# A decoder layer on one core: six elementwise operations per item change from GpSimd to VectorE

## The chip, the cores and the metric

The kernel runs on 1 core of one Trainium2 chip. The metric is device time in microseconds (us) from the first to the last instruction of the program, with what lies around it. Engines are named as in the profile: PE is TensorE (matrix multiply), DVE is VectorE, ACT is ScalarE, POOL is GpSimd, and SP is the engine whose queue issues the DMAs.

## The reference, cut to what matters

The input is x, 16 sequences of 128 tokens of 256 channels, and a context of the same shape. Three layers follow one another, each with a residual:

```python
x = x + _L0_attn_ref(_layernorm(x), ...)                                   # time mix, then channel mix
x = x + _L0_xattn_ref(16, 128, 256, w, u, _layernorm(x), ctx_2048)         # a recurrence over the 128 tokens
x = x + _L0_ffn_ref(_layernorm(x), w_router, wg, wu, wd, sg, su, sd)       # 8 routed experts, top 2, and 2 shared
```

Of the first layer two products matter here: a = e2 * v, divided by b = e1 * bb + e2 (the time mix), and the residual sum behind it. Of the second the recurrence matters, with y = (A * p + E * vt) / (A * q + E) for each token, where p and q are running sums of E2 * vt and E2. The third layer routes every token to two of eight experts by the top two of sigmoid scores.

## The kernel before, in words

**Items and passes.** The 16 sequences are taken two at a time: 8 items of 256 tokens. The work of an item is cut into four stages, known by the first letters of the names: `t_` (time mix), `c_` (channel mix), `d_` (the recurrence, the last layernorm and the router's logits; its first statistics already run at the end of the pass of the channel mix), and the pieces `p_hi`/`p_lo` that split the experts' weights into two float16 halves. A software pipeline of 11 passes ("slots", numbered 0 to 10 here) runs all of them: in a pass `s`, a step written with offset `o` in an engine's list works on item `s - o`. Passes 0 to 3 and 8 to 10 are written out, passes 4 to 7 are two rounds of a loop of two passes. An item's steps are so spread over four passes, with offsets 0 to 3.

**What sets the order.** Each engine has a hand-written list of `(offset, step)`, given to `slots` (lines 249 to 267). The engine runs its steps in that order in each pass, and each step waits on semaphores for what it needs (`wait_ge`, `after`). Nothing is reordered: a step that waits holds all that stands behind it in its engine's list. In passes 9 and 10 the lists also hold the first shared-expert blocks (`gate`, `h_low`, `take_y` on DVE; `gate_up`, `turn_h`, `down` on PE; `silu`, `h_high` on ACT).

**Steps that the change and the prediction name.**
- `t_wkv` (POOL, L484): a times the inverse exponential; `t_g` (DVE, L775) gates the result, PE's `t_o` projects it, `t_x1` (DVE, L779) adds the residual.
- `d_e2v` (POOL, L497) and `d_ev` (POOL, L502): products of exponentials with the context. `d_sp` (DVE, L861) scans the first; `d_nd` (DVE, L878) adds the second. `d_sq` (DVE, L855) scans without either.
- `d_y` (POOL, L506): numerator times the reciprocal that `d_rden` (DVE, L882) gives. PE's `d_yT` turns it; `d_x3` (DVE, L887) adds it to the residual; `d_st4` takes its statistics and `d_xf` (DVE, L729) normalises.
- `d_xlo` (POOL, L515): the low float16 half of the normalised, transposed tokens. It needs PE's transposes of `xf` and then ACT's `d_xfT` (L648, L650).
- `c_xs` (POOL, L491): the residual that `c_x2` (DVE, L813) adds to `c_z` (DVE, L808). Behind them DVE runs `d_stats`, `c_diff` (L734) and, in the next pass of the lists, `d_hn` (L729), which waits for POOL's `d_rs`, PE's router logits and `d_xlo`.
- Tiny steps of POOL that stay: `t_rs`, `c_rs`, `d_rs`, `d_rs4`, powers of 128x2 numbers behind the statistics.

On DVE the scan `d_o` (L830) is the first step of a pass that nothing of the change touches directly; a pass is measured here from one `d_o` to the next.

**SP.** The list of SP (lines 363 to 367) issues a pass's loads and stores in order. `load_residual_x` loads the next `xres` once `c_xs` of the item before is done; behind it stand `store_x3`, `store_pair(0)`, `load_raw(0)`, `store_xf`, `store_pair(1)`, `load_raw(1)`, and then the next pass with `load_x_item` (`xin`), which `t_stats` needs.

**After the passes.** The router on DVE, the scatter of rows by indirect DMA on POOL, the routed experts, and the last shared expert follow; they aren't touched.

Of the kernel before, what the change touches and what calls it, by code (L numbers as in the profile page):

```python
# [29 lines left out]
ALU = mybir.AluOpType  # L30
# [5 lines left out]
HC = H // P  # L36
NS = 2
# [46 lines left out]
def build(nc, x, ctx, vecs, attn_w, expert_w, router_w, out):  # L84
    with ExitStack() as held:
        S = {n: held.enter_context(nc.semaphore(n)) for n in SEMS}
# [16 lines left out]
        def kept(name, shape, dt=F32):  # L103
            return sb(held, name, shape, dt)
# [10 lines left out]
        x_pairs = kept("x_pairs", [P, TILES, 2, H], F16)  # L115
# [14 lines left out]
        with ExitStack() as ph1:  # L130
            def p1(name, shape, dt=F32):
                return sb(ph1, name, shape, dt)
# [4 lines left out]
            D = dict(  # L137
                ex=p1("d_ext", [P, 5, HC * NS, T]), e2v=p1("d_e2vt", [P, HC * NS, T]),
                pq=p1("d_pqt", [P, 2, HC * NS, T + 1]), nd=p1("d_ndt", [P, 2, HC * NS, T]),
                o=p1("d_ot", [P, HC * NS, T + 1]), dd=p1("d_ddt", [P, HC * NS, T]), kT=p1("d_kTt", [P, HC * NS, T]),  # L140
                hn=p1("d_hnt", [P, W2H]), x3=p1("x3", tokmaj), xf=p1("xf", tokmaj),
                st=p1("d_st", [P, NS, 6]), mv=p1("d_mvt", [P, NS, 2]), r=p1("d_rr", [P, 2, NS]),
                st4=p1("d_st4", [P, NS, 6]), mv4=p1("d_mv4t", [P, NS, 2]), r4=p1("d_r4", [P, 2, NS]))
            x2 = [p1(f"x2_{k}", tokmaj) for k in range(2)]
            ctxin = p1("ctxin", [P, HC * NS, T])
# [9 lines left out]
            xres = p1("xres", tokmaj)  # L155
            F = dict(
                st=p1("t_st", [P, NS, 6]), mv=p1("t_mvt", [P, NS, 2]), r=p1("t_rr", [P, 5, NS]),
                xn=p1("t_xnt", tokmaj), hn=p1("t_hnt", tokmaj), hT=p1("t_hTt", padded), d=p1("t_d", chan),
                mixv=p1("t_mv_", chan), mixr=p1("t_mr_", chan), mixk=p1("t_mk_", chan), th=p1("t_th", chan),
                e=p1("t_et", chan), ei=p1("t_ei", chan), a=p1("t_at", chan),  # L160
                g=p1("t_g", chan), x1=[p1(f"x1_{k}", tokmaj) for k in range(2)])
            C = dict(
                st=p1("c_st", [P, NS, 6]), mv=p1("c_mvt", [P, NS, 2]), r=p1("c_rr", [P, 2, NS]),
                xs=p1("c_xst", tokmaj), hn=p1("c_hnt", tokmaj), hT=p1("c_hTt", padded), d=p1("c_d", chan),
                mixk=p1("c_mk_", chan), mixr=p1("c_mr_", chan),
                s=p1("c_st_", [P, FC, TOK]), tc=p1("c_tc", tokmaj), x2=x2)
# [55 lines left out]
        def after(eng, sem, i, per=1):  # L222

            if isinstance(i, int) and i <= 0:
                return
            eng.wait_ge(sem, i * per)
# [22 lines left out]
        def slots(eng, order):  # L249

            def slot(s, k):
                for offset, step, *args in order:
                    if args:
                        if isinstance(s, int) and s == offset:
                            step(*args)
                    elif not isinstance(s, int) or 0 <= s - offset < ITEMS:
                        step(s - offset if offset else s, (k - offset) % 2)  # L260
            for s in range(4):
                slot(s, s % 2)
            with eng.Fori(2, ITEMS // 2) as pair_of_slots:
                slot(pair_of_slots * 2, 0)
                slot(pair_of_slots * 2 + 1, 1)
            for s in range(ITEMS, SLOTS):
                slot(s, s % 2)
# [156 lines left out]
        def _(pool):  # L424
# [52 lines left out]
                wait_apart(pool, (S["d_mv4"], i + 1), (S["d_xf"], i))  # L477
                rsqrt(D["mv4"][:, :, 1], D["r4"], S["d_rs4_chain"], S["d_rs4"], i)

            def t_wkv(i, k):  # L480

                pool.wait_ge(S["t_a"], i + 1)
                pool.wait_ge(S["t_einv"], i + 1)
                nc.gpsimd.tensor_tensor(F["a"][:], F["a"][:], F["ei"][:], ALU.mult).then_inc(S["t_wkv"], 1)  # L484

            def c_xs(i, k):

                pool.wait_ge(S["t_x1"], i + 1)
                pool.wait_ge(S["xres_in"], 16 * i + 16)
                after(pool, S["c_x2"], i)  # L490
                nc.gpsimd.tensor_tensor(C["xs"][:], xres[:], F["x1"][k][:], ALU.add).then_inc(S["c_xs"], 1)  # L491

            def d_e2v(i, k):
                pool.wait_ge(S["d_exp2"], i + 1)
                pool.wait_ge(S["ctx_in"], 16 * i + 16)
                after(pool, S["d_sp"], i)
                nc.gpsimd.tensor_tensor(D["e2v"][:], D["ex"][:, 2], ctxin[:], ALU.mult).then_inc(S["d_e2v"], 1)  # L497

            def d_ev(i, k):
                pool.wait_ge(S["d_exp1"], i + 1)  # L500
                after(pool, S["d_nd"], i)
                nc.gpsimd.tensor_tensor(D["ex"][:, 0], D["ex"][:, 1], ctxin[:], ALU.mult).then_inc(S["d_ev"], 1)  # L502

            def d_y(i, k):
                pool.wait_ge(S["d_rden"], i + 1)
                nc.gpsimd.tensor_tensor(D["nd"][:, 0], D["nd"][:, 0], D["nd"][:, 1], ALU.mult).then_inc(S["d_y"], 1)  # L506

            def d_xlo(i, k):

                pool.wait_ge(S["d_xfT"], i + 1)  # L510
                pool.wait_ge(S["d_xhi"], i + 1)
                high = x_pairs[:, bass.ds(i * NS, NS), 0, :].rearrange("p n (c t) -> p n c t", c=HC)
                low = x_pairs[:, bass.ds(i * NS, NS), 1, :].rearrange("p n (c t) -> p n c t", c=HC)
                for n in range(NS):
                    last = nc.gpsimd.tensor_tensor(low[:, n], D["hn"][:].rearrange("p (c n t) -> p n c t", c=HC, n=NS)[:, n], high[:, n], ALU.subtract)  # L515
                last.then_inc(S["d_xlo"], 1)

            slots(pool, [(1, t_wkv), (3, d_e2v), (0, t_rs), (3, d_ev), (1, c_rs), (2, c_xs),
                         (3, d_y), (3, d_rs4), (3, d_xlo), (2, d_rs)])


            pool.wait_ge(S["zero_out"], 16 * ITEMS)
            pool.wait_ge(S["r_rows"], 1)
            for g in range(TILES // GROUP):
                k = g % 2
# [21 lines left out]
            with pool.Fori(1, TILES // 2) as pair_of_tiles:  # L547
                t = pair_of_tiles * 2
# [160 lines left out]
        def _(dve):  # L709
            v = nc.vector  # L710
# [26 lines left out]
            def mix(dst, hT, d, name, ready):  # L737

                for c in range(HC):
                    last = v.scalar_tensor_tensor(dst[:, c, :].rearrange("p (n t) -> p n t", n=NS), d[:, c, :].rearrange("p (n t) -> p n t", n=NS),  # L740
                                                  V[name][c], hT[:, c, :, 0:T], ALU.mult, ALU.add)
                last.then_inc(ready, 1)
# [14 lines left out]
            def t_mix(n):  # L757
                def step(i, k):
                    dve.wait_ge(S["t_diff"], i + 1)
                    after(dve, S["t_" + n], i)  # L760
                    mix(F["mix" + n], F["hT"], F["d"], "tm_m" + n, S["t_mix" + n])
                return step
# [178 lines left out]
            def p_lo(j):  # L941
                def step(i, k):
                    dve.wait_ge(S["p_hi"][j], i + 1)
                    v.tensor_tensor(pair[j][:, 1, :], raw[j][:], pair[j][:, 0, :], ALU.subtract).then_inc(S["p_lo"][j], 1)  # L944
                return step

            slots(dve, [(3, d_hn), (3, p_lo(2)), (10, gate, 0), (2, c_mixk), (2, c_mixr), (3, d_o), (10, h_low, 0), (3, d_arg),
                        (10, gate, 1), (3, d_dd), (1, p_lo(3)), (1, t_a), (10, h_low, 1), (3, d_sq), (10, gate, 2), (10, take_y, 0, 0),
                        (0, t_stats), (1, t_g), (3, d_sp), (3, d_ap), (10, h_low, 2), (10, gate, 3), (10, take_y, 1, 1),
                        (1, t_x1), (0, t_xn), (1, c_stats), (3, d_nd), (1, c_hn), (3, d_rden), (10, h_low, 3), (10, gate, 4),  # L950
                        (1, p_lo(0)), (0, t_diff), (10, take_y, 2, 0), (0, t_mix("k")), (0, t_mix("v")), (3, d_x3), (3, d_st4), (2, p_lo(1)),
                        (10, h_low, 4), (10, take_y, 3, 1), (0, t_mix("r")), (3, d_xf), (2, c_z), (10, gate, 5), (2, c_x2),
                        (2, d_stats), (1, c_diff)])


            n = [0]
# [122 lines left out]
            with dve.Fori(1, TILES // 2 - 1) as pair_of_tiles:  # L1079
                for k in range(2):  # L1080
                    t = pair_of_tiles * 2 + k
# [281 lines left out]
```

## Time and profile before

| what | value |
| --- | --- |
| time, median of 3 runs | 775.91 us (775.74 to 776.71) |
| the profiled execution's own time | 778.27 us |
| its span | 776.5 us |
| DVE busy | 500.1 us (64% of the span) |
| PE busy | 650.3 us (84%) |
| POOL busy | 195.6 us (25%) |
| passes 0 to 10 | up to about 389 us of the span |

The profile is one execution. Busy time says how long instructions of an engine ran; the idle time before an instruction is shown with what ended it. A mean over the whole span mixes two stages: the passes, and the experts behind them. So the views that are cut to a stretch (the timeline of an engine, groups of instructions of a window) say more here than the shares.

### The profile page before, as it was taken

Reading aid. Unit: us, or ns where it says so; the run is one execution under the profiler, and the core shown is the slowest. Engines: PE = TensorE matmul, PEld = TensorE weight load, DVE = VectorE, ACT = ScalarE, POOL = GpSimd, SP = SyncE. Lnnn points to the kernel's source line nnn. Section 1 sums busy time; section 2 is a strip of 40 time slices with the busy share of each in tenths; the row PEclk is TensorE's granted clock in tenths of the full one; section 3 lists DMA queues with packets and bytes.
Section 4 is the critical chain, followed back from the end, with each engine's and each line's share of the span. In section 5 each row is a group of like instructions: output and inputs, shape, how many; then the busy total and the mean of one; then the engine's idle time right before and its main releaser. Section 6 shows DMA issues by size and latency. Waiting matters only on the chain. (4 is left out here: it accounts for less than half of the span.)

```text
span 776.5 us, 13467 instructions
## 1 busy us (share of the span) xinstructions
PE 650.3 (84%) x3836; PEld 483.3 (62%) x3837; DVE 500.1 (64%) x956; ACT 291.2 (37%) x506; POOL 195.6 (25%) x262
## 2 busy tenths in 40 slices
PE   3595876867776777697989979999999999999995
PEld 2384665655655666474657656666776676667664
DVE  3659888888988987876785434444444444446665
ACT  3356354363526262525232323333333333332321
POOL 2231425253433423331107700000000000024433
PEclk9799899988888987798999999999999999999998
DMA  6367264644545261823879611111111111124434
GB/s 242 134 249 235 78 232 124 228 128 167 174 157 184 79 210 48 321 73 134 321 269 404 239 55 55 42 41 54 41 41 54 41 47 48 35 69 143 126 111 115
DMA packets 55472, 107.68 MB, mean 139 GB/s; under 512 B 5648, under 2 KB 35088, under 8 KB 55056
## 3 DMA queue, kind: packets, MB, share of 16 engines
q1 hardware_dynamic: 52368, 98.87, 37.7%
q0 software_dynamic: 3072, 8.39, 3.4%
q8 instruction: 19, 0.31, 0.2%
q14 instruction: 13, 0.11, 0.0%
HBM read 64.64 MB, written 42.60 MB: 138 GB/s over the span
## 5 line engine op out<-in xcount | busy, mean ns | idle before, releaser
L915 DVE TENSOR_TENSOR m_hlo<-psum,m_hhi 128x640 f16<-128x640 f32 x71 | 58.4, 823 | 98.3 <-ACT m_hhi L683 98.2
L683 ACT ACTIVATE m_hhi<-psum 128x640 f16<-128x640 f32 x71 | 50.0, 704 | 136.7 <-PE psum L1241 136.7
L1211 PE MATMUL psum<-W,m_hhi 128*128 (+1 forms) x355 | 96.8, 273 | 3.8 <-DVE m_hlo L915 3.8
L1212 PE MATMUL psum<-W,m_hhi 128*128 (+1 forms) x355 | 96.8, 273 | 0.0
L1213 PE MATMUL psum<-W,m_hlo 128*128 (+1 forms) x355 | 96.8, 273 | 0.0
L909 DVE TENSOR_TENSOR m_h<-m_sg,psum 128x512 f32<-128x512 f32 x71 | 48.7, 686 | 60.9 <-PE psum L1213 58.1
L1211 PE MATMUL psum<-W,m_xhi 128*128 x234 | 80.7, 345 | 1.3 <-issue 1.3
L1212 PE MATMUL psum<-W,m_xhi 128*128 x234 | 80.6, 345 | 0.0
L1213 PE MATMUL psum<-W,m_xlo 128*128 x234 | 80.6, 344 | 0.0
L539 POOL COPY m_ix<-slot_ix 128x1 uint32 (+1 forms) x32 | 4.9, 180 | 267.8 <-DMA results<-m_y 242.7
L1106 PE MATMUL psum<-c_mk_,aw 128*128 128x256 f32 x256 | 63.5, 405 | 4.2 <-ACT c_st_ L614 3.2
L1211 PE MATMUL psum<-W,x_pairs 128*128 128x512 f16 (+1 forms) x192 | 67.0, 349 | 0.0
L1212 PE MATMUL psum<-W,x_pairs 128*128 128x512 f16 (+1 forms) x192 | 66.9, 349 | 0.0
L1213 PE MATMUL psum<-W,x_pairs 128*128 128x512 f16 (+1 forms) x192 | 66.7, 348 | 0.0
L1114 PE MATMUL psum<-aw,c_st_ 128*128 128x256 f32 x256 | 62.1, 400 | 0.0
L1106 PEld LDWEIGHTS psum<-c_mk_,aw 128*128 128x128 f32 x256 | 53.3, 209 | 13.7 <-issue 4.9
L1241 PE MATMUL psum<-ident_sb,m_h 128*128 128x128 f32 x355 | 51.8, 278 | 6.8 <-DVE m_h L911 5.4
L1114 PEld LDWEIGHTS psum<-aw,c_st_ 128*128 128x128 f32 x256 | 51.4, 203 | 7.5
L674 ACT ACTIVATE m_sg<-psum 128x512 f32<-128x512 f32 x71 | 42.4, 597 | 33.4 <-PE psum L1213 33.4
L676 ACT ACTIVATE m_sg<-psum 128x128 f32<-128x128 f32 x71 | 19.7, 278 | 93.4 <-PE psum L1213 93.4
L1114 PE MATMUL psum<-aw,t_g 128*128 128x256 f32 x64 | 25.5, 567 | 34.9 <-DVE t_g L775 34.9
L944 DVE TENSOR_TENSOR pair<-raw,pair 128x1200 f16<-128x1200 f32 x32 | 44.3, 1385 | 6.2 <-ACT pair L661 6.2
(179 smaller groups left out, 1262.1 us busy)
## 6 DMA issues: line engine op xcount, KB each, us to landing
raw<-expert_w SPq DMA_DIRECT2D x32, 600.0 KB, 5.4
pairs<-pair SPq DMA_DIRECT2D x32, 600.0 KB, 3.8
W<-pairs SPq DMA_DIRECT2D x10, 1920.0 KB, 8.7
results<-m_y SPq DMA_DIRECT2D x55, 128.0 KB, 1.7
rows<-zeros SPq DMA_DIRECT2D x8, 640.0 KB, 6.5
m_x<-rows SPq DMA_DIRECT2D x39, 128.0 KB, 2.1
xin<-x SPq DMA_DIRECT2D x8, 256.0 KB, 5.5
aw<-attn_w SPq DMA_DIRECT2D x2, 1024.0 KB, 7.6
```

The source lines that it names most:

```text
L674: act_fn(M["sg"][:, 0:512], pG, ACT.Silu).then_inc(S["b_silu"], 1)
L676: act_fn(M["sg"][:, 512:INNER], pGU[:, 0:128], ACT.Silu).then_inc(S["b_silu"], 1)
L683: act_fn(M["hhi"][:], pH, ACT.Identity).then_inc(S["b_hhi"], 1)
L909: v.tensor_tensor(M["h"][:, 0:512], M["sg"][:, 0:512], pU, ALU.mult).then_inc(S["b_h"], 1)
L915: v.tensor_tensor(M["hlo"][:], pH, M["hhi"][:], ALU.subtract).then_inc(S["b_hlo"], 1)
L944: v.tensor_tensor(pair[j][:, 1, :], raw[j][:], pair[j][:, 0, :], ALU.subtract).then_inc(S["p_lo"][j], 1)
L1106: last = pe.matmul(ps[:, m * TOK:(m + 1) * TOK], w[:, c, o * P:(o + 1) * P], src[:, c, :], start=(c == 0), stop=(c == HC - 1))
L1114: last = pe.matmul(ps[:, n * H:(n + 1) * H], src[:, c, n * P:(n + 1) * P], w[:, c, :], start=(c == 0), stop=(c == inputs - 1))
L1211: pe.matmul(ps, x_of(0, c), w_of(0, c), start=(c == 0), stop=False)
L1212: pe.matmul(ps, x_of(0, c), w_of(1, c), start=False, stop=False)
L1213: last = pe.matmul(ps, x_of(1, c), w_of(0, c), start=False, stop=(c == inputs - 1))
L1241: last = pe.transpose(pH[:, c * P:(c + 1) * P], M["h"][:, c * P:(c + 1) * P], ident[:])
```

## The change

The six steps `t_wkv`, `c_xs`, `d_e2v`, `d_ev`, `d_y` and `d_xlo` are written with the same operands and waits, on DVE in place of POOL, and stand in DVE's list each just ahead of the step that needs its result (`d_xlo` and `c_xs` between `d_xf` and `c_z`).

```diff
-            slots(pool, [(1, t_wkv), (3, d_e2v), (0, t_rs), (3, d_ev), (1, c_rs), (2, c_xs),
-                         (3, d_y), (3, d_rs4), (3, d_xlo), (2, d_rs)])
+            slots(pool, [(0, t_rs), (1, c_rs), (3, d_rs4), (2, d_rs)])
...
+            def d_xlo(i, k):
+
+                dve.wait_ge(S["d_xfT"], i + 1)
+                dve.wait_ge(S["d_xhi"], i + 1)
...
-                        (0, t_stats), (1, t_g), (3, d_sp), (3, d_ap), (10, h_low, 2), (10, gate, 3), (10, take_y, 1, 1),
-                        (1, t_x1), (0, t_xn), (1, c_stats), (3, d_nd), (1, c_hn), (3, d_rden), (10, h_low, 3), (10, gate, 4),
+                        (0, t_stats), (1, t_wkv), (1, t_g), (3, d_e2v), (3, d_sp), (3, d_ap), (10, h_low, 2), (10, gate, 3), (10, take_y, 1, 1),
+                        (1, t_x1), (0, t_xn), (1, c_stats), (3, d_ev), (3, d_nd), (1, c_hn), (3, d_rden), (3, d_y), (10, h_low, 3), (10, gate, 4),
                         (1, p_lo(0)), (0, t_diff), (10, take_y, 2, 0), (0, t_mix("k")), (0, t_mix("v")), (3, d_x3), (3, d_st4), (2, p_lo(1)),
-                        (10, h_low, 4), (10, take_y, 3, 1), (0, t_mix("r")), (3, d_xf), (2, c_z), (10, gate, 5), (2, c_x2),
+                        (10, h_low, 4), (10, take_y, 3, 1), (0, t_mix("r")), (3, d_xf), (3, d_xlo), (2, c_xs), (2, c_z), (10, gate, 5), (2, c_x2),
                         (2, d_stats), (1, c_diff)])
```

How the rows of DVE's program move, at three places (t_at is `t_wkv`'s tile, d_pqt that of the two scans, d_ndt numerator and denominator). In the loop of passes 4 to 7, from the statistics of x to the residual `t_x1`, before:

```order
L724 BN_AGGR t_mvt<-t_st 128x2 x2
L775 SCALAR_TENSOR_TENSOR t_g<-t_th,t_at 128x512
L861 SCALAR_TENSOR_TENSOR d_pqt<-d_ext,d_e2vt 128x128 x4
L871 TENSOR_TENSOR d_ndt<-d_pqt,d_ext 128x512 x2
L779 SCALAR_TENSOR_TENSOR x_0<-psum,t_xnt 128x512
L729 TENSOR_SCALAR t_xnt<-xin,t_mvt,t_rr 128x256 x2
```

and with the change:

```order
L685 BN_AGGR t_mvt<-t_st 128x2 x2
L912 TENSOR_TENSOR t_at<-t_at,t_ei 128x512
L736 SCALAR_TENSOR_TENSOR t_g<-t_th,t_at 128x512
L925 TENSOR_TENSOR d_e2vt<-d_ext,ctxin 128x512
L822 SCALAR_TENSOR_TENSOR d_pqt<-d_ext,d_e2vt 128x128 x4
L832 TENSOR_TENSOR d_ndt<-d_pqt,d_ext 128x512 x2
L740 SCALAR_TENSOR_TENSOR x_0<-psum,t_xnt 128x512
```

`t_wkv` now stands directly ahead of `t_g`, and `d_e2v` between `t_g` and `d_sp`, which hence also lies ahead of `t_x1`.

The end of the same pass of the loop, from `d_xf` on (xf, x_pairs of `d_xlo`, c_xst of `c_xs`, c_tc of `c_z`), before:

```order
L729 TENSOR_SCALAR xf<-x,d_mv4t,d_r 128x256 x2
L808 SCALAR_TENSOR_TENSOR c_tc<-c_tc,psum 128x512
L813 SCALAR_TENSOR_TENSOR x_1<-c_tc,c_xst 128x512
L720 BN_STATS d_st<-x_1 128x6 x2
L724 BN_AGGR d_mvt<-d_st 128x2 x2
L734 TENSOR_TENSOR c_d<-c_hTt 128x512
```

and with the change:

```order
L690 TENSOR_SCALAR xf<-x,d_mv4t,d_r 128x256 x2
L943 ISA
L943 REGISTER_ALU
L943 TENSOR_TENSOR x_pairs<-d_hnt,x_pairs 128x256
L943 ISA
L943 TENSOR_TENSOR x_pairs<-d_hnt,x_pairs 128x256
L917 ISA
L919 TENSOR_TENSOR c_xst<-xres,x_1 128x512
L769 SCALAR_TENSOR_TENSOR c_tc<-c_tc,psum 128x512
L774 SCALAR_TENSOR_TENSOR x_1<-c_tc,c_xst 128x512
```

The two halves of `d_xlo`, with register work for their address, come directly behind `d_xf`, then `c_xs`; all that stood behind `d_xf` now stands behind them.

In pass 10, where the shared-expert blocks are woven in (m_y of `take_y`, m_hlo of `h_low(3)`), before:

```order
L920 COPY m_y<-psum 128x256
L878 TENSOR_TENSOR d_ndt<-d_ndt,d_ext 128x1024
L882 RECIPROCAL d_ndt<-d_ndt 128x512
L915 TENSOR_TENSOR m_hlo<-psum,m_hhi 128x640
L909 TENSOR_TENSOR m_h<-m_sg,psum 128x512
```

and with the change:

```order
L881 COPY m_y<-psum 128x256
L930 TENSOR_TENSOR d_ext<-d_ext,ctxin 128x512
L839 TENSOR_TENSOR d_ndt<-d_ndt,d_ext 128x1024
L843 RECIPROCAL d_ndt<-d_ndt 128x512
L934 TENSOR_TENSOR d_ndt<-d_ndt 128x512
L876 TENSOR_TENSOR m_hlo<-psum,m_hhi 128x640
L870 TENSOR_TENSOR m_h<-m_sg,psum 128x512
```

`d_ev` and `d_y` now both lie ahead of `h_low(3)`.

## Rows read from the trace of the kernel before

**Rows 1.** The page: its first line; over 40 slices DVE's busy tenths, and the transfers' rate.

```profile
span 776.5 us, 13467 instructions
...
DVE  3659888888988987876785434444444444446665
...
GB/s 242 134 249 235 78 232 124 228 128 167 174 157 184 79 210 48 321 73 134 321 269 404 239 55 55 42 41 54 41 41 54 41 47 48 35 69 143 126 111 115
```

**Rows 2.** POOL, groups by line: tiles, shapes, count | busy us, mean ns | idle before, releasers.

```profile
L497 POOL TENSOR_TENSOR d_e2vt<-d_ext,ctxin 128x512 f32<-128x512 f32 x8 | 11.0, 1374 | 21.9 <-ACT d_ext L641 21.9
L484 POOL TENSOR_TENSOR t_at<-t_at,t_ei 128x512 f32<-128x512 f32 x8 | 10.4, 1305 | 85.0 <-DVE t_at L768 85.0
```

**Rows 3.** DVE's timeline of pass 4: start us, length us, instruction, idle before and releaser.

```profile
110.12 1.36 DVE L830 TENSOR_TENSOR_SCAN d_ot<-vec,d_kTt 128x128 f32<-128x128 f32 x4
...
113.71 1.40 DVE L944 TENSOR_TENSOR pair<-raw,pair 128x1200 f16<-128x1200 f32 x1
...
115.62 3.42 DVE L855 TENSOR_TENSOR_SCAN d_pqt<-d_ext 128x128 f32<-128x128 f32 x4
118.96 0.72 DVE L720 BATCH_NORM_STATS2 t_st<-xin 128x6 f32<-128x256 f32 x2
...
124.40 0.69 DVE L779 SCALAR_TENSOR_TENSOR x<-psum,t_xnt 128x512 f32<-128x512 f32 x1 [1.03 <-PE psum L1114]
...
128.97 1.67 DVE L729 TENSOR_SCALAR c_hnt<-x,c_mvt,c_rr 128x256 f32<-128x256 f32 x2 [0.86 <-POOL c_rr L448]
...
135.08 1.74 DVE L734 TENSOR_TENSOR t_d<-t_hTt 128x512 f32<-128x512 f32 x1
...
142.60 0.73 DVE L729 TENSOR_SCALAR xf<-x,d_mv4t,d_r 128x256 f32<-128x256 f32 x2 [0.20 <-POOL d_r L448]
143.25 0.68 DVE L808 SCALAR_TENSOR_TENSOR c_tc<-c_tc,psum 128x512 f32<-128x512 f32 x1
143.97 0.69 DVE L813 SCALAR_TENSOR_TENSOR x<-c_tc,c_xst 128x512 f32<-128x512 f32 x1
...
145.59 0.25 DVE L724 BATCH_NORM_AGGREGATE d_mvt<-d_st 128x2 f32<-128x6 f32 x2
...
148.34 0.73 DVE L729 TENSOR_SCALAR d_hnt<-x,d_mvt,d_rr 128x256 f32<-128x256 f32 x2 [0.86 <-POOL d_rr L448]
...
151.89 1.36 DVE L830 TENSOR_TENSOR_SCAN d_ot<-vec,d_kTt 128x128 f32<-128x128 f32 x4
```

**Rows 4.** ACT's timeline of pass 4, the second copy of the turned xf.

```profile
144.74 0.60 ACT L650 ACTIVATE d_hnt<-psum 128x512 f32<-128x512 f32 x1
```

**Rows 5.** DVE's timeline of passes 3 to 9, single rows.

```profile
68.23 1.36 DVE L830 TENSOR_TENSOR_SCAN d_ot<-vec,d_kTt 128x128 f32<-128x128 f32 x4
...
278.43 0.74 DVE L729 TENSOR_SCALAR d_hnt<-x,d_mvt,d_rr 128x256 f32<-128x256 f32 x2 [2.18 <-PE psum L1196]
...
282.58 1.36 DVE L830 TENSOR_TENSOR_SCAN d_ot<-vec,d_kTt 128x128 f32<-128x128 f32 x4
...
288.09 4.44 DVE L855 TENSOR_TENSOR_SCAN d_pqt<-d_ext 128x128 f32<-128x128 f32 x4
...
309.20 0.69 DVE L887 TENSOR_TENSOR x<-x,psum 128x512 f32<-128x512 f32 x1 [2.17 <-PE psum L1185]
...
316.85 0.25 DVE L724 BATCH_NORM_AGGREGATE d_mvt<-d_st 128x2 f32<-128x6 f32 x2 [0.55 <-DVE d_st L720]
...
318.65 0.73 DVE L729 TENSOR_SCALAR d_hnt<-x,d_mvt,d_rr 128x256 f32<-128x256 f32 x2 [0.86 <-POOL d_rr L448]
...
322.20 1.36 DVE L830 TENSOR_TENSOR_SCAN d_ot<-vec,d_kTt 128x128 f32<-128x128 f32 x4
```

**Rows 6.** PE's timeline of pass 10, the first product of `down(3)`.

```profile
379.23 0.28 PE L1211 MATMUL psum<-W,m_hhi 128*128 128x256 f16 x1 [0.80 <-DVE m_hlo L915]
```

**Rows 7.** SP's timeline of pass 4, the loads of the residual and of the next x.

```profile
130.37 0.34 SPq L296 DMA_DIRECT2D xres<-x  x1
...
145.62 1.17 SPq L292 DMA_DIRECT2D xin<-x  x1
```

More of the change, by code:

```diff
@@ L478, in d_rs4 @@
                 rsqrt(D["mv4"][:, :, 1], D["r4"], S["d_rs4_chain"], S["d_rs4"], i)
[L480 to L516, printed above, removed]
-            slots(pool, [(1, t_wkv), (3, d_e2v), (0, t_rs), (3, d_ev), (1, c_rs), (2, c_xs),
-                         (3, d_y), (3, d_rs4), (3, d_xlo), (2, d_rs)])
+            slots(pool, [(0, t_rs), (1, c_rs), (3, d_rs4), (2, d_rs)])
             pool.wait_ge(S["zero_out"], 16 * ITEMS)
@@ L945, in p_lo, with t_wkv, c_xs @@
                 return step
+            def t_wkv(i, k):
+                dve.wait_ge(S["t_a"], i + 1)
+                dve.wait_ge(S["t_einv"], i + 1)
+                v.tensor_tensor(F["a"][:], F["a"][:], F["ei"][:], ALU.mult).then_inc(S["t_wkv"], 1)
+            def c_xs(i, k):
+                dve.wait_ge(S["t_x1"], i + 1)
+                dve.wait_ge(S["xres_in"], 16 * i + 16)
+                after(dve, S["c_x2"], i)
+                v.tensor_tensor(C["xs"][:], xres[:], F["x1"][k][:], ALU.add).then_inc(S["c_xs"], 1)
@@ new lines, in d_e2v, with d_ev @@
+            def d_e2v(i, k):
+                dve.wait_ge(S["d_exp2"], i + 1)
+                dve.wait_ge(S["ctx_in"], 16 * i + 16)
+                after(dve, S["d_sp"], i)
+                v.tensor_tensor(D["e2v"][:], D["ex"][:, 2], ctxin[:], ALU.mult).then_inc(S["d_e2v"], 1)
+            def d_ev(i, k):
+                dve.wait_ge(S["d_exp1"], i + 1)
+                after(dve, S["d_nd"], i)
+                v.tensor_tensor(D["ex"][:, 0], D["ex"][:, 1], ctxin[:], ALU.mult).then_inc(S["d_ev"], 1)
@@ new lines, in d_y @@
+            def d_y(i, k):
+                dve.wait_ge(S["d_rden"], i + 1)
+                v.tensor_tensor(D["nd"][:, 0], D["nd"][:, 0], D["nd"][:, 1], ALU.mult).then_inc(S["d_y"], 1)
+            def d_xlo(i, k):
+                dve.wait_ge(S["d_xfT"], i + 1)
+                dve.wait_ge(S["d_xhi"], i + 1)
+                high = x_pairs[:, bass.ds(i * NS, NS), 0, :].rearrange("p n (c t) -> p n c t", c=HC)
+                low = x_pairs[:, bass.ds(i * NS, NS), 1, :].rearrange("p n (c t) -> p n c t", c=HC)
+                for n in range(NS):
+                    last = v.tensor_tensor(low[:, n], D["hn"][:].rearrange("p (c n t) -> p n c t", c=HC, n=NS)[:, n], high[:, n], ALU.subtract)
+                last.then_inc(S["d_xlo"], 1)
```

## The prediction

> **What bounds the kernel now.** I read the page first. DVE's busy tenths stand at 8 or 9 in most of the slices of the passes, and at 4 behind them [rows 1]: only the passes, the first half of the span, can gain or lose, and there DVE sets the pace. The reader should next look at DVE's timeline of one pass, and ask of every row whether it is longer than the same shape elsewhere, and what it waited for. Pass 4 lasts 151.89 - 110.12 = 41.77 us from scan to scan [rows 3]. Two kinds of loss stand in it. One is stretched rows: the four scans of `d_sq` take 3.42 us, those of `d_o`, of the same shape, 1.36; `c_hn` takes 1.67 us, `d_hn` of the same shape 0.73; `t_diff` takes 1.74 us, where a sum of two 128x512 tiles takes 0.69 [rows 3]. Each stretched row lies beside one or two of POOL's 128x512 products (the first two of an item take 1.31 and 1.37 us [rows 2]). The other loss is waits: 1.03 us for PE's `t_o`, 0.86 for POOL's `c_rs`, 0.20, and 0.86 for `d_rs` [rows 3]; in pass 7 `d_hn` even waits 2.18 us for PE's logits [rows 5].
>
> **A row against a rule.** On the price of sharing, the row says: under 1.31 + 1.37 = 2.68 us of POOL's work `d_sq` grew by 3.42 - 1.36 = 2.06 us [rows 2, 3], about 1.03 per product. The Trainium skill ("SBUF — State Buffer", section "Who interferes with whom") says that the port pair that DVE and GpSimd share is an exclusive lock, so that the second instruction fully blocks. By that alone the refund on `d_sq` would be 2.68 us and not 2.06, some 0.6 us more a pass and 4 us over six passes; the measured stretch is used.
>
> **The change, part by part, on pass 4.** Durations are of the profiled execution (778.27 us, 1.8 around its span of 776.5 [rows 1]; the median is 775.91). No moved operation was seen on DVE. Five are 128x512 in float32: the nearest row is `c_x2`, 0.69 us, 0.72 from the start of `c_z` when it hangs on the step just before [rows 3]. I take 0.72 where the next step needs the result, 0.65 for `c_xs`, and bound both by 0.6 and 0.8. The two halves of `d_xlo` (128x256, float16 out) I put between 0.5 and 0.75 us by `p_lo`'s 1.40 for 1200 elements and `d_hn`'s 0.73 for two halves [rows 3], and take 0.6.
>
> 1. `d_sq` without company: -2.06.
> 2. `t_wkv` ahead of `t_g`: +0.72. So `t_g`, and PE's `t_o` behind it, come 1.34 us earlier.
> 3. `d_e2v` ahead of `d_sp`: +0.72. It is hidden: DVE waited 1.03 us for `t_o` at `t_x1` anyway. `t_x1` moves with `t_o` by -1.34; DVE is ready at -0.62 - 1.03, so 0.31 us of wait is left.
> 4. `d_ev` ahead of `d_nd`: +0.72. It lies in the wait for `c_rs`, but `d_nd` still runs between the two tiny steps of `c_rs`, the second of which then starts late, as now. The wait of 0.86 could vanish or stay; I take 0.60, near the row, since the same neighbour is there. `c_hn` starts at -1.34 + 0.72 - 0.26 = -0.88.
> 5. `c_hn` alone: -0.94. `d_y`: +0.69. `t_diff` alone: -1.05. PE gets `d_y` earlier, and `d_x3` doesn't wait in this pass. `d_xf` ends at -0.88 - 0.94 + 0.69 - 1.05 = -2.18, that is 31.03 us after the scan where it ended 33.21 after it.
> 6. `d_xlo` waits. Its data are ready at 144.74 + 0.60 = 145.34, which is 2.01 us behind the end of `d_xf` (142.60 + 0.73) [rows 3, 4]. With some 0.2 for the address registers DVE stands still for 2.2 us. Before, `c_z`, `c_x2` and the statistics filled this time.
> 7. `d_xlo` and `c_xs`: +1.25. From `c_z` to the end of the statistics as before, 145.84 - 143.25 = 2.59. From there to `d_hn` by way of POOL's `d_rs` 318.65 - 317.10 = 1.55, as in pass 8, where nothing of POOL stood in between [rows 5]. From `d_hn` to the next scan 151.89 - 148.34 = 3.55.
>
> The new pass is 31.03 + 2.2 + 1.25 + 2.59 + 1.55 + 3.55 = 42.2 us, 0.4 more than the old one: what the port gives back by `d_xf` (2.18) is spent in the tail (11.1 us after `d_xf` in place of 8.56).
>
> **The sum.** Passes 3 to 7 take 282.58 - 68.23 = 214.35 us [rows 5], 42.87 on average, because in the later ones `d_hn` waits longer for PE. With the change `d_rs` comes after PE there too, so that wait is gone; I take 42.2 plus 0.2 for a somewhat later PE, 5 x 42.4 = 212.0: -2.35. Pass 8: `d_sq` stood beside three products (4.44 us), refund 3.08; `t_wkv` and `d_e2v` +1.44; again `t_x1` follows `t_g`, so -2.36 there; `d_ev` with the wait +0.46, `c_hn` -0.94, `d_y` +0.69, and the 2.17 us that `d_x3` waited for PE's turn of `d_y` go [rows 5]: -4.2 at `d_x3` as the chain of PE allows. Its tail grows as in pass 4, by 2.6, and by 0.3 more since it had fewer waits: -1.3. Pass 2 has `t_wkv` and `c_xs` and keeps its waits for PE and ACT: +1.3. In pass 9 PE's and ACT's channel mix sets the time of `d_x3`, so the refund is lost; of the tail's growth `d_hn` hands on some 0.8. In pass 10 PE already waits 0.80 us for `h_low(3)` [rows 6]; `d_e2v`, `d_ev` and `d_y` now stand ahead of it (2.1 us), less some 0.3 that the scan gives back before ACT's `silu` is met: +1.85 (bounds 0 and 2.9). What follows (router, scatter, experts) hangs on the end of pass 10 and moves with it.
>
> +1.3 - 2.35 - 1.3 + 0.8 + 1.85 = +0.3 us: 776.2 on the median. 0.2% (1.55 us) is about what a measurement of this kernel can tell from no change, so this is "no change". The bounds of steps 4, 6 and 7 are worth about 1 us a pass either way, but not all at once.
>
> **The rivals.**
> - **Faster, the second step of `c_rs` gets through.** If it runs between `d_ev` and `d_nd`, the 0.60 of step 4 goes, in six passes -3.6, and if PE's `t_o` is a little quicker so do the 0.31 of step 3 in five, -1.5: 776.2 - 5.1 = 771.1. For it: with its products gone POOL has an idle port more often. Against: now too `d_nd` runs ahead of `c_hn`, and it waits 0.86 [rows 3]. 0.30 for times over 0.2% faster.
> - **Slower, the queue of SP.** `xres` was issued 20 us into the pass, `xin` 15 us later [rows 7]. `load_residual_x` waits for `c_xs`, which moves to about 34 us; it and the seven transfers behind it, with `xin` last, are then issued in one burst: by their shapes four of 0.61 MB and four of 0.26, 3.5 MB. At 321 GB/s, the fullest slices of the passes [rows 1], `xin` lands some 11 us after (an estimate), 3 to 4 us into the next pass; `t_stats` needs it at 118.96 - 110.12 = 8.8 now, 6.8 after the change [rows 3]. It decides when `xin` is over 3 us later than that. Priced at 1.5 us in five passes: +7.5, 783.7. 0.08.
> - **Slower, a longer stall at `d_xlo`.** PE idles longer ahead of the turn of `xf`. If the turn and ACT's copy take half a microsecond more in five passes, as PE's late logits in pass 7 hint, 2.5 us: 778.7. It decides from 0.3 us a pass on. 0.19.
> - **Slower, nothing is given back.** DVE is the fullest engine of the passes, and gets 4 x 0.72 + 0.65 + 0.6 = 4.1 us more an item: 8 x 4.1 = 33 us, 809, if the stretched rows had another cause than POOL. Against it: `d_sq` grows with the number of products beside it, 3.42 with two and 4.44 with three [rows 3, 5]. 0.03. The Trainium skill ("Perfetto Trace Analysis", "Optimizing Scalar/DVE Operations") advises for a saturated DVE to move work off it, which would speak for this case; it adds that between GpSimd and DVE this might not help, as they share a port. By that addition, the trace agrees.
> - That the change doesn't do what it says is excluded: the program's rows show the six steps on DVE.
>
> **How the numbers follow.** The forecast, within 0.2%, gets 0.40; faster 0.30; slower 0.08 + 0.19 + 0.03 = 0.30. The range leaves out the price of the queue and the case without refund, and one in ten below: 770.8 to 780.5.
>
> **What would show it.** In the new profile: `d_sq` at 1.4 us, `c_hn` 0.73, `t_diff` 0.7; a new wait of DVE on ACT ahead of L943 of about 2.2 us a pass (16 us over 8 items); no wait of `d_hn` for PE's logits; a wait of 0.3 to 0.9 at `c_hn`; passes 3 to 7 of 41.5 to 43 us, more equal than before; POOL's tiny steps only. Wrong, if DVE waits for `xin`, if `c_hn` doesn't wait at all, or if DVE's stall at `d_xlo` is under 1.5 us.

## The result and the profile after

The change made the kernel slower: 793.51 us, median of 4 runs (793.2 to 793.9), against 776.09 us (775.74 to 776.71, 4 runs) for the kernel before on the same chip. The ratio is 1.0217, with a 95% interval of 1.0201 to 1.0233. Forecast were 776.2 us, and 780.5 at most. The profiled execution took 793.34 us; its page answers to [rows 1]:

```profile
span 791.6 us, 13467 instructions
...
PE 658.0 (83%) x3836; PEld 488.9 (62%) x3837; DVE 500.8 (63%) x1012; ACT 291.8 (37%) x506; POOL 130.1 (16%) x206
...
DVE  3659969698887969776877334444444444446665
```

The medians lie 17.4 us apart. The profiled execution of the kernel before was 2.2 us above its median, so the traces show 15.1 us of this: the span is 15.1 us longer, while DVE's busy time is 500.8 us against 500.1. The time is not in DVE's work. DVE's tenths in the passes have become uneven: sixes and sevens stand where eights stood.

Passes 3 to 7 cut out by windows show the same. The columns are start and end, length, busy time (and count) of PE, PEld, DVE, ACT and POOL, granted clock of PE, share of the DMA engines, and GB/s. Before:

```profile
68.23:282.58 214.35, 155.82 (x665) 129.97 (x664) 187.64 (x336) 98.99 (x156) 83.35 (x95) 0.87 0.49 160
```

After:

```profile
68.42:296.11 227.69, 161.97 (x665) 134.38 (x664) 185.74 (x371) 99.50 (x156) 40.99 (x60) 0.81 0.46 153
```

DVE works 1.90 us less and idles 15.24 us more. The groups of its instructions over the passes tell why the work is equal: the first three rows are what shrank, the next is the first of what came, `t_wkv` (`d_ev` takes 5.3 us too, `c_xs`, `d_e2v` and `d_y` 5.5 each), the last is one of the halves of `d_xlo` (the other takes 3.0 us as well).

```profile
L816 DVE TENSOR_TENSOR_SCAN d_pqt<-d_ext 128x128 f32<-128x128 f32 x32 | 10.9, 402 | 0.3 <-ACT d_ext L602 0.3
...
L690 DVE TENSOR_SCALAR c_hnt<-x,c_mvt,c_rr 128x256 f32<-128x256 f32 x16 | 5.9, 409 | 5.9 <-POOL c_rr L448 5.9
...
L695 DVE TENSOR_TENSOR t_d<-t_hTt 128x512 f32<-128x512 f32 x8 | 5.5, 685 | 3.3 <-ACT t_hTt L523 3.3
...
L912 DVE TENSOR_TENSOR t_at<-t_at,t_ei 128x512 f32<-128x512 f32 x8 | 5.3, 659 | 0.0
...
L943 DVE TENSOR_TENSOR x_pairs<-d_hnt,x_pairs 128x256 f32 x8 | 3.0, 422 | 10.3 <-ACT d_hnt L611 10.3
```

Before, the first three groups were these:

```profile
L855 DVE TENSOR_TENSOR_SCAN d_pqt<-d_ext 128x128 f32<-128x128 f32 x32 | 26.3, 883 | 0.3 <-ACT d_ext L641 0.3
...
L729 DVE TENSOR_SCALAR c_hnt<-x,c_mvt,c_rr 128x256 f32<-128x256 f32 x16 | 12.4, 815 | 7.6 <-POOL c_rr L448 7.6
...
L734 DVE TENSOR_TENSOR t_d<-t_hTt 128x512 f32<-128x512 f32 x8 | 10.8, 1344 | 3.3 <-ACT t_hTt L562 3.3
```

They shrank from 26.3 + 12.4 + 10.8 = 49.5 us to 10.9 + 5.9 + 5.5 = 22.3, so 27.2 us were given back. The six steps brought 5.3 + 5.5 + 5.5 + 5.3 + 5.5 + 3.0 + 3.0 = 33.1 us. The exchange is nearly even, and the rival "nothing is given back" is out.

Now DVE's timeline of pass 4, which answers to [rows 3]:

```profile
114.50 1.36 DVE L791 TENSOR_TENSOR_SCAN d_ot<-vec,d_kTt 128x128 f32<-128x128 f32 x4
...
120.01 1.36 DVE L816 TENSOR_TENSOR_SCAN d_pqt<-d_ext 128x128 f32<-128x128 f32 x4
...
132.35 0.73 DVE L690 TENSOR_SCALAR c_hnt<-x,c_mvt,c_rr 128x256 f32<-128x256 f32 x2 [0.58 <-POOL c_rr L448]
...
144.76 0.73 DVE L690 TENSOR_SCALAR xf<-x,d_mv4t,d_r 128x256 f32<-128x256 f32 x2 [0.19 <-POOL d_r L448]
148.23 0.76 DVE L943 TENSOR_TENSOR x_pairs<-d_hnt,x_pairs 128x256 f32 x2 [2.74 <-ACT d_hnt L611]
...
149.51 0.68 DVE L769 SCALAR_TENSOR_TENSOR c_tc<-c_tc,psum 128x512 f32<-128x512 f32 x1
...
151.86 0.25 DVE L685 BATCH_NORM_AGGREGATE d_mvt<-d_st 128x2 f32<-128x6 f32 x2 [0.16 <-DVE d_st L681]
...
155.52 0.82 DVE L690 TENSOR_SCALAR d_hnt<-x,d_mvt,d_rr 128x256 f32<-128x256 f32 x2 [2.31 <-PE psum L1195]
156.76 1.41 DVE L905 TENSOR_TENSOR pair<-raw,pair 128x1200 f16<-128x1200 f32 x1 [0.42 <-ACT pair L622]
...
159.67 1.37 DVE L791 TENSOR_TENSOR_SCAN d_ot<-vec,d_kTt 128x128 f32<-128x128 f32 x4
```

Up to `d_xf` the pass is as forecast. Behind it stand the wait at `d_xlo` (2.74 us), which was in the sum, and two that were not: `d_hn` waits 2.31 us for PE's logits, and `p_lo(2)` 0.42 us for ACT. PE's timeline of the same pass shows what held the logits (L1195):

```profile
145.55 1.12 PE L1098 MATMUL psum<-ident_sb,xf 128*128 128x128 f32 x4 [4.31 <-DVE xf L690]
150.34 1.09 PE L1098 MATMUL psum<-ident_sb,c_hnt 128*128 128x128 f32 x4 [3.67 <-DVE c_tc L769]
151.22 3.30 PE L1105 MATMUL psum<-t_mk_,aw 128*128 128x256 f32 x8
154.36 0.95 PE L1195 MATMUL psum<-rw,d_hnt 128*128 128x8 f32 x8
```

In the kernel before, once `xf` was there, the same four steps followed one another without a stop:

```profile
143.39 0.65 PE L1099 MATMUL psum<-ident_sb,xf 128*128 128x128 f32 x4 [1.26 <-DVE xf L729]
144.08 0.63 PE L1099 MATMUL psum<-ident_sb,c_hnt 128*128 128x128 f32 x4
144.54 1.89 PE L1106 MATMUL psum<-t_mk_,aw 128*128 128x256 f32 x8
146.27 0.95 PE L1196 MATMUL psum<-rw,d_hnt 128*128 128x8 f32 x8
```

Two things differ: when the second row starts, and how long PE then needs up to the end of the logits, 155.31 - 150.34 = 4.97 us in place of 147.22 - 144.08 = 3.14. The second row of each is `c_turn`, the turn of `c_hn`. In the code it waits for `c_z` (`after(pe, S["c_z"], i)`, L1146), because it writes the PSUM tile pC, from which `c_z` still reads the channel mix of the item before. DVE now runs `c_z` only behind `d_xlo`; so PE stands at `c_turn`, and behind `c_turn` in PE's list stand `t_k` and the logits `d_lg`, for which `d_hn` waits. **The stall at `d_xlo` is paid twice:** first by DVE itself, then by DVE at `d_hn`, because the step that frees PE was queued behind the stall, and PE, once free, ran slowly. From the end of `d_xf` to `d_hn` it took 155.52 - 145.49 = 10.03 us, where before it took 148.34 - 143.33 = 5.01 [rows 3]. By an estimate, the late start alone would not have made `d_hn` wait for PE. POOL's `d_rs`, for which `d_hn` waits too, ends at 152.60 + 1.15 = 153.75:

```profile
152.60 1.15 POOL L448 TENSOR_TENSOR d_rr<-d_rr,mhalf 128x2 f32<-128x2 f32 x1
```

With the 3.14 us of before, the logits would have ended at 150.34 + 3.14 = 153.48, ahead of it. The same sum in passes 3, 5, 6 and 7, where PE takes 4.65 to 6.01 us for the three steps, puts the logits 0.27 us ahead of `d_rs` as well. That is worked out from rows; no run changes PE's rate alone.

ACT hands the delay on: its step behind the logits, `d_es`, stands ahead of `p_hi(2)`, for which `p_lo(2)` waits.

Over the passes the waits of DVE (us in total, times, longest) sum up so:

```profile
DVE x_pairs L943 <- ACT d_hnt L611: 18.4, 8, 2.7
...
DVE d_hnt L690 <- PE psum L1195: 13.2, 5, 3.3
...
DVE pair L905 <- ACT pair L622: 7.6, 7, 3.1
```

and PE's for `c_z`, after, in the first fence, and before, in the second, so:

```profile
PE psum L1098 <- DVE c_tc L769: 23.7, 7, 3.7
```

```profile
PE psum L1099 <- DVE c_tc L808: 2.0, 2, 1.8
```

### The profile page after: what moved, and what is told of

The parts are those of the page before. It is cut to its first block, busy times and chain, and to the rows that moved or that the text cites. A ratio compares the mean times of both kernels' runs of the same rounds, so it can differ in the third digit from the quotient of the medians.

```text
span 791.6 us, 13467 instructions
## 1 busy us (share of the span) xinstructions
PE 658.0 (83%) x3836; PEld 488.9 (62%) x3837; DVE 500.8 (63%) x1012; ACT 291.8 (37%) x506; POOL 130.1 (16%) x206
## 4 chain that ended last, share of the span: by engine, by line
PE 38%; POOL 4%; DVE 4%; issue 3%; DMA 2%; ACT 0%; SPq 0%; POOLq 0%; DVEq 0%; ACTq 0%
PE psum L1210 11%; PE psum L1211 11%; PE psum L1212 11%; POOL rows L490 4%; PE psum L1240 4%; PE psum L1204 1%; DMA m_x<-rows 1%; DVE d_ndt L843 0%; DMA m_g<-results,m_ix 0%; DMA rows<-r_eq,slot_ix 0%; DVE m_hlo L876 0%; DVE m_y L881 0%; DVE m_h L870 0%; DVE r_gt L983 0%; DVE d_ndt L839 0%
## 5 line engine op out<-in xcount | busy, mean ns | idle before, releaser
L1113 PE MATMUL psum<-aw,c_st_ 128*128 128x256 f32 x256 | 57.7, 379 | 0.0
L1113 PEld LDWEIGHTS psum<-aw,c_st_ 128*128 128x128 f32 x256 | 48.1, 190 | 6.2
```

Source lines behind the costliest of these rows:

```text
L1113: last = pe.matmul(ps[:, n * H:(n + 1) * H], src[:, c, n * P:(n + 1) * P], w[:, c, :], start=(c == 0), stop=(c == inputs - 1))
```

## The experiments

The theory, A in the expectations, is the loop just described: `d_xlo` waits for ACT, `c_z` is behind it, PE's `c_turn` waits for `c_z`, and `d_hn` for the logits behind `c_turn`. The rivals do without `c_z`: B lays the loss on `d_xlo` too, but not on the order of the two, so that swapping them changes nothing; C lays it on the amount of work that DVE has received. Each of the seven was timed beside the kernel before on the same chip; e1 to e4 shared one chip and its runs of before (776.55 us, 774.86 to 778.6), e5 to e7 another (775.18, 774.68 to 777.56).

**e1: `c_z` first.** The changed kernel with one swap in DVE's list:

```diff
-(3, d_xf), (3, d_xlo), (2, c_xs), (2, c_z), (10, gate, 5), (2, c_x2),
+(3, d_xf), (2, c_z), (3, d_xlo), (2, c_xs), (10, gate, 5), (2, c_x2),
```

> One edit on the changed kernel: in VectorE's list c_z stands ahead of d_xlo, so order d_xf, c_z, d_xlo, c_xs, c_x2. Theory A (TensorE's c_turn waits for c_z to free its PSUM bank; c_z stands behind the stalled d_xlo, and behind c_turn stand t_k and the logits d_lg, for which d_hn waits): TensorE's wait for c_z (23.7 us in 7 times after the change) falls under 4 us, d_hn's wait for the logits under 3 us in all, passes 3 to 7 take some 42 us each, and the time is 776 to 781. Theory B (the stall of d_xlo itself costs, and pushes everything of the pass back): the stall of 2.2 to 2.7 us stays, and so does the time, 791 to 794. Theory C (VectorE simply has too much work now): 791 to 794.

Measured: 773.94 us (772.84 to 776.05, 10 runs), ratio to before 0.9969 (0.9954 to 0.9985). Moving one step of 0.68 us ahead of two takes some 793.5 - 773.9 = 19.6 us off the changed kernel. Pass 4 in the timeline of DVE:

```profile
141.26 0.68 DVE L769 SCALAR_TENSOR_TENSOR c_tc<-c_tc,psum 128x512 f32<-128x512 f32 x1
143.81 0.76 DVE L943 TENSOR_TENSOR x_pairs<-d_hnt,x_pairs 128x256 f32 x2 [1.87 <-ACT d_hnt L611]
...
148.60 0.73 DVE L690 TENSOR_SCALAR d_hnt<-x,d_mvt,d_rr 128x256 f32<-128x256 f32 x2 [0.86 <-POOL d_rr L448]
```

and of PE:

```profile
142.09 1.09 PE L1098 MATMUL psum<-ident_sb,c_hnt 128*128 128x128 f32 x4
142.97 2.98 PE L1105 MATMUL psum<-t_mk_,aw 128*128 128x256 f32 x8
145.78 0.95 PE L1195 MATMUL psum<-rw,d_hnt 128*128 128x8 f32 x8
```

`c_turn` follows the turn of `xf` (141.40 us) at once, and `d_hn` waits for `d_rs` alone, as the forecast had it. PE needs 4.64 us from `c_turn` to the end of the logits here too; it starts early enough. DVE still waits 1.87 us at `d_xlo`. The time is 2.1 us below what A gave, those of B and C are over 17 us off: A stands, B and C fall.

**e2: `d_xlo` back on GpSimd**, the other five on DVE:

```diff
-slots(pool, [(0, t_rs), (1, c_rs), (3, d_rs4), (2, d_rs)])
+slots(pool, [(0, t_rs), (1, c_rs), (3, d_rs4), (3, d_xlo), (2, d_rs)])
...
-(3, d_xf), (3, d_xlo), (2, c_xs), (2, c_z),
+(3, d_xf), (2, c_xs), (2, c_z),
```

> One edit on the changed kernel: d_xlo goes back to GpSimd, the five other operations stay on VectorE. Theory A and B: no stall behind d_xf, c_z 0.6 us after it, the logits in time: passes 3 to 7 of 40 to 41 us, time 760 to 766, better than both kernels. Theory C (too much work on VectorE): it sheds only 0.76 us of an item's 4.3, so 787 to 791.

Measured: 770.28 us (769.5 to 770.52, 4 runs), ratio 0.9915 (0.9895 to 0.9936). Faster than before, but short of what was expected; passes 3 to 7 take 207.86 us, 41.6 each. DVE's waits show what now comes last:

```profile
DVE d_hnt L700 <- PE psum L1195: 10.2, 6, 2.7
...
DVE pair L915 <- ACT pair L632: 8.6, 8, 3.1
```

So without the stall DVE reaches `d_hn` before PE has the logits through, since `t_k` stands ahead of them, and PE takes 4.07 to 5.70 us from `c_turn` to the end of the logits in passes 3 to 7. The five steps are worth 0.85% in these places.

**e3: `d_xlo` alone**, the kernel before with nothing else moved:

```diff
-             (3, d_y), (3, d_rs4), (3, d_xlo), (2, d_rs)])
+             (3, d_y), (3, d_rs4), (2, d_rs)])
...
-(3, d_xf), (2, c_z),
+(3, d_xf), (3, d_xlo), (2, c_z),
```

> One edit on the kernel before: only d_xlo goes to VectorE, directly behind d_xf; the five other operations stay on GpSimd. Theory A and B: the tail of a pass grows as with the whole change, by some 5 us in passes 3 to 7, while nothing is given back ahead of d_xf: 798 to 806, slower than the whole change. Theory C: 0.76 us more an item, 776 to 782.

Measured: 801.71 us (799.85 to 803.05, 4 runs), ratio 1.032 (1.0293 to 1.0348). Two instructions of 0.76 us together, in this place, cost 25 us. Pass 4 of DVE:

```profile
149.80 0.76 DVE L944 TENSOR_TENSOR x_pairs<-d_hnt,x_pairs 128x256 f32 x2 [2.74 <-ACT d_hnt L640]
...
157.25 0.73 DVE L719 TENSOR_SCALAR d_hnt<-x,d_mvt,d_rr 128x256 f32<-128x256 f32 x2 [3.08 <-PE psum L1196]
```

The same two waits. C falls once more: the harm is the place, not the amount.

**e4: `d_xlo` late.** The changed kernel, with `d_xlo` behind the statistics:

```diff
-(3, d_xf), (3, d_xlo), (2, c_xs), (2, c_z), (10, gate, 5), (2, c_x2),
-(2, d_stats), (1, c_diff)])
+(3, d_xf), (2, c_z), (2, c_xs), (10, gate, 5), (2, c_x2),
+(2, d_stats), (3, d_xlo), (1, c_diff)])
```

> On the changed kernel d_xlo moves behind d_stats, ahead of c_diff, and c_xs behind c_z: order d_xf, c_z, c_xs, c_x2, d_stats, d_xlo, c_diff. All six operations stay on VectorE. Theory A and B: the stall at d_xlo is hidden (under 0.5 us a pass), c_turn and the logits come as in the kernel before, d_hn waits at most 1 us for d_rs: passes 3 to 7 of 39.5 to 41 us, time 758 to 766. Theory C (too much work): 790 to 794.

Measured: 767.26 us (766.46 to 767.8, 4 runs), ratio 0.9878 (0.9857 to 0.9899), just outside what was expected. Pass 4:

```profile
145.11 0.76 DVE L943 TENSOR_TENSOR x_pairs<-d_hnt,x_pairs 128x256 f32 x2
...
147.58 0.83 DVE L690 TENSOR_SCALAR d_hnt<-x,d_mvt,d_rr 128x256 f32<-128x256 f32 x2 [1.11 <-PE psum L1195]
```

`d_xlo` doesn't wait at all: `c_z`, `c_xs`, `c_x2` and the statistics fill the time in which PE and ACT make its operand. What is left is the logits behind `t_k`, 1.11 us, and 0.41 us of `p_lo(2)` for ACT. This version beats both kernels.

**e5: the logits ahead of `c_turn`.** The changed kernel, with the other end of the loop cut, on PE:

```diff
-(10, down, 4, 0, shared0), (1, c_turn), (9, begin_blocks, 0), (0, t_k), (3, d_lg), (2, d_turn),
+(10, down, 4, 0, shared0), (3, d_lg), (1, c_turn), (9, begin_blocks, 0), (0, t_k), (2, d_turn),
```

> On the changed kernel VectorE's list stays as it is; in TensorE's list d_lg moves ahead of c_turn (d_xfT, d_lg, c_turn, t_k in place of d_xfT, c_turn, t_k, d_lg). c_z stays behind the stalled d_xlo. Theory A (the logits are late only because they queue behind c_turn, which waits for c_z, and behind t_k): d_hn's wait for the logits (13.2 us) falls under 2 us, TensorE still waits some 20 us for c_z at c_turn, passes 3 to 7 of 42 to 43 us, time 776 to 782. Theory B2 (what is late behind c_z matters by another way, as c_hT or t_k for ScalarE's t_q and d_kT): d_o then waits for d_kT, and the time stays over 785.

Measured: 782.22 us (779.29 to 783.04, 4 runs), ratio 1.008 (1.0049 to 1.0111): 0.2 us above what A gave. DVE's row of `d_hn`, and PE's two steps, in pass 4:

```profile
152.13 0.74 DVE L690 TENSOR_SCALAR d_hnt<-x,d_mvt,d_rr 128x256 f32<-128x256 f32 x2 [0.58 <-POOL d_rr L448]
```

```profile
146.35 1.88 PE L1195 MATMUL psum<-rw,d_hnt 128*128 128x8 f32 x8 [1.35 <-ACT d_hnt L611]
148.68 1.09 PE L1098 MATMUL psum<-ident_sb,c_hnt 128*128 128x128 f32 x4 [0.45 <-DVE c_tc L769]
```

The stall at `d_xlo` is as long as ever, `c_turn` still comes late (148.68), and yet the second payment is gone. So it ran through the logits; B2 falls, since no `d_o` waits for `d_kT`. Of PE's wait for `c_z` only 4.6 us in all are left, not about 20, since PE spends that time on ACT's copy and on the logits.

**e6: e4 and the logits ahead of `t_k`**, to take the 1.11 us of e4:

```diff
-(10, down, 4, 0, shared0), (1, c_turn), (9, begin_blocks, 0), (0, t_k), (3, d_lg), (2, d_turn),
+(10, down, 4, 0, shared0), (1, c_turn), (3, d_lg), (9, begin_blocks, 0), (0, t_k), (2, d_turn),
```

> On the best kernel so far (d_xlo behind d_stats, c_z first; 767.3) d_lg stands between c_turn and t_k in TensorE's list. There d_hn still waits 1.1 us a pass for the logits and p_lo(2) 0.4 for ScalarE, both behind t_k. If those waits come from t_k: they go, d_hn waits for d_rs at most, passes 3 to 7 of 39.5 to 40.5 us, time 758 to 764. If they don't: 766 to 768.

Measured: 766.79 us (763.71 to 768.16, 4 runs), ratio 0.9875 (0.9845 to 0.9905): no different from e4. The step in view did what it should: `d_hn` waits for the logits in no pass (in pass 4 for nothing), and passes 3 to 7 take 201.65 us against 204.99 in e4. The time is the one named for waits that stay, though these waits went. The gain was given back in two other places. `t_k` is later now, and ACT's `t_q` (L550) waits for it; `d_kT`, the source of the next scan, stands behind `t_q` on ACT. DVE's rows, and ACT's:

```profile
143.60 0.73 DVE L690 TENSOR_SCALAR d_hnt<-x,d_mvt,d_rr 128x256 f32<-128x256 f32 x2
...
147.88 1.37 DVE L791 TENSOR_TENSOR_SCAN d_ot<-vec,d_kTt 128x128 f32<-128x128 f32 x4 [0.52 <-ACT d_kTt L587]
```

```profile
146.53 0.84 ACT L550 ACTIVATE t_et<-psum,neg_first 128x256 f32<-128x256 f32 x2 [2.19 <-PE psum L1105]
```

And pass 9 is 37.09 us long where it is 32.80 in e4, with a wait of `p_lo(2)` for ACT of up to 5.5 us in DVE's waits:

```profile
DVE pair L905 <- ACT pair L622: 11.9, 5, 5.5
```

**e7: the same edit of PE's list on the kernel before.**

> On the kernel before only TensorE's list changes, as in the run above: d_lg between c_turn and t_k. Passes 6 and 7, where d_hn waited 2.2 us for the logits, should fall to about 42 us as passes 3 to 5; the others stay. Time 771 to 775 if that is all, 776 if ScalarE or d_rs end last there in any case.

Measured: 780.65 us (776.72 to 780.9, 5 runs), ratio 1.0069 (1.0049 to 1.0089): slower, against the expectation. In place of the logits `d_hn` waits for `d_rs` here, 8.3 us in 8 times. The profiled execution is the fastest of its runs (776.72 us), and its passes 3 to 7 take 212.34 us, less than before; passes 6 and 7 fell to 41.74 and 43.00 us. Pass 9 grew, as in e6: it takes 32.45 us against 31.48 before, with 2.61 us of wait of `p_lo(2)` for ACT against 1.06. So moving the logits forward has a price there. Where the slower runs lose their 4 us no trace shows; it stays open.

## Why the prediction was wrong

**What held.** Steps 1 to 5: the end of `d_xf` was forecast 31.03 us after the scan and lies at 145.49 - 114.50 = 30.99. At `t_x1`, where step 3 left 0.31 us of wait, DVE waits for nothing in pass 4, and 0.28 to 0.43 us in passes 3 and 5 to 8. `d_sq` takes 1.36 us, `c_hn` 0.73, `t_diff` 0.68; `c_hn` waits 0.58 us (0.60 was taken), so the faster rival, a `c_rs` that gets through, didn't come. The refund on `d_sq` in pass 4 is the 2.06 us of the row. The lock in "Who interferes with whom" of the Trainium skill ("SBUF — State Buffer") would have made it 2.68; the trace doesn't agree with the whole length, and the row decides. Step 6 had the mechanism, and its size was nearly right: a wait of 2.74 us where 2.2 was taken; over all items 18.4 where 16 was said. PE runs the turn of `xf` in 1.12 us in place of 0.65, after 4.31 us of idle time in place of 1.26; this is the 0.5 us that the rival of the longer stall had named. `c_z` starts 1.28 us after `d_xlo` (1.25), and its statistics end 2.60 later (2.59).

**The step that failed** is 7, with the sentence in the sum that rests on it, "With the change `d_rs` comes after PE there too, so that wait is gone". It put 1.55 us from the end of the statistics to `d_hn`, on the chain over `d_rs`, as if PE's logits kept their time. They don't: they stand behind `c_turn`, which waits for `c_z`, which the change puts behind the stall. The prediction moved `c_z` on DVE by 2.2 + 1.25 us, and asked what is queued behind it on DVE, but not who waits for it on PE. Nor did it have a term for a slower PE, beyond 0.2 us a pass; by the estimate above, the wait needs both. The measured distance is 155.52 - 152.11 = 3.41 us, 1.86 more; from `d_hn` to the scan it is 4.15 in place of 3.55, for the same reason by way of ACT; and 0.54 belong to step 6. Pass 4 so takes 31.0 + 2.74 + 1.28 + 2.60 + 3.41 + 4.15 = 45.2 us, not 42.2. Read in the same way over passes 3 to 7, the two distances of step 7 are 2.20 and 0.62 us too short on average, 14.1 us in the five passes. The stall adds 1.7, what lies ahead of it 0.9, and 1.0 had been set aside for a later PE: 14.1 + 1.7 + 0.9 - 1.0 = 15.7 us, by which the forecast of these passes fell short (227.69 - 212.0).

e1 is the counterproof: with `c_z` ahead of the stall `d_hn` waits for `d_rs`, as step 7 had it, pass 4 takes 41.6 us, and the forecast of 776.2 us comes out 2.3 us above its time. There is luck in how near that is, since e1 also fills part of the stall with `c_z`, which the forecast didn't do. e5 is the closer test, since it leaves DVE's list alone: `d_hn` waits for `d_rs`, and passes 3 to 7 take 284.40 - 69.80 = 214.6 us where 212.0 was forecast. Its span is 780.0 - 776.5 = 3.5 us above that of before, and its median 7.0 us, where +0.3 was forecast. So step 7 carries most of the miss, and not all of it.

**The smaller terms.** Up to pass 3's first scan the change cost 0.2 us and not 1.3; pass 8 took 1.6 us off (1.3); pass 9 added 2.0 (0.8); pass 10 added 1.2 (1.85). With passes 3 to 7 (+13.3) these make the 15.1 us of the spans.

**The rivals.** From pass 3 on no wait of DVE for `xin` appears (two at the start, 3.1 us in all, are there in the kernel before too, 3.2 us), so the queue of SP didn't decide. The rival of SP did ask what another engine holds behind a moved step, `c_xs`. Of PE's list behind `c_z` the same was not asked. The rival of the longer stall came true in small (0.3 us a pass on average).

## What to carry to other kernels

A step that waits, put into an engine's ordered list, delays every signal that the steps behind it give. So for each of these ask what it sets free on other engines (here a PSUM tile), and what is queued there behind the waiting step. Ask also how long that engine then needs, and price it with its slow rows as well as with its fast ones. Put the step whose result frees somebody ahead of the one that waits, and the one that waits behind work that was to be done anyway: the same six steps cost 2.2% with `d_xlo` directly behind its source, and gain 1.2% with `d_xlo` four steps later.

## What was not expected of the chip

- PE's rate after idle time. In the 5 us in which PE runs `c_turn` and `t_k` of pass 4, it was granted 0.59 of its full clock, a mix of its two levels, 1.2 and 2.4 GHz, after a stretch of 9 us in which it was busy 1.35 us:

```profile
141.00:150.00 9.00, 1.35 (x6) 0.72 (x4) 5.88 (x14) 1.15 (x3) 1.88 (x2) 0.66 0.00 0
150.00:155.00 5.00, 4.66 (x19) 4.10 (x19) 2.58 (x7) 1.02 (x2) 1.34 (x2) 0.59 0.84 237
```

  The eight products of `t_k` took 3.30 us there. In the kernel before they took 1.89, and the 5 us around them were granted 1.00, the upper level; in pass 6 after the change they took 3.62 at 0.50, the lower one:

```profile
143.00:148.00 5.00, 3.80 (x24) 3.30 (x24) 3.81 (x9) 2.71 (x7) 2.20 (x4) 1.00 1.03 338
```

```profile
241.20:244.70 3.50, 3.50 (x11) 2.79 (x10) 1.40 (x5) 1.02 (x2) 1.36 (x2) 0.50 1.07 294
```

  So by the estimate above the wait for the logits would not be there at the rate of before. The rate isn't the cause by itself either: in e1 `t_k` takes 2.98 us after the same 4.31 us of idle time, and `d_hn` doesn't wait for the logits. Nor does that one gap tell the rate: in the kernel before, PE waited 2.95 us for `xf` in pass 3 and 2.94 in pass 6, and took 3.15 and 5.62 us from `c_turn` to the end of the logits. What sets it stays open.
- The six steps on DVE and the stretch that they had caused from POOL weigh nearly the same: 33.1 us added, 27.2 given back on three groups alone, and DVE's busy time of the whole program within 0.7 us. The value of such a move is decided by the waits.
